# The head sums' reciprocal in the second attention, on ScalarE with a Newton step on VectorE

### What does this kernel compute?

```python
def _L1_xattn_ref(query, key, value, Wq_w, Wq_b, Wk_w, Wk_b, Wv_w, Wv_b, Wo_w, Wo_b):
    ...
    energy = jnp.einsum('bhqd,bhkd->bhqk', Qh, Kh) * scale
    attn = jax.nn.softmax(energy, axis=1)          # over the 16 heads
    out = jnp.einsum('bhqk,bhkd->bhqd', attn, Vh)
    out = out.transpose(0, 2, 1, 3).reshape(b, -1, D_MODEL)
    return out @ Wo_w.T + Wo_b
x = x + jnp.tanh(g_xattn[1]) * _L1_xattn_ref(_layernorm(x, axis=-1), ctx_1024, ctx_1024, ...)
```

### What does the change do?

The reciprocal on VectorE (`hsum` to `hsum`) is replaced by an estimate exp(-ln(sum)) in two ScalarE instructions (`estimate1`) and one Newton step in two VectorE instructions (`inverse1`): with r the estimate and s the sum, (s*r - 2)*r, which is minus the improved reciprocal. The minus is taken back where ScalarE copies the outputs (`scale=-1.0`). ScalarE issues the estimate of unit u-1 behind its first exponential of unit u, ahead of its next copy. VectorE's Newton step stands right ahead of the normalisation. `middle_k` moves on ScalarE to ahead of `split_q`, and `low_k` on VectorE to ahead of both halves of the normalisation. A table set with both the exponential and the logarithm is named at the start of the stage. GpSimd's `add_bias` waits on the same sum as before, in the new count of steps.

```diff
                     if L == 1:
-                        pool.wait_ge(s["sum1_step"], 6 * b + 5)
+                        pool.wait_ge(s["sum1_step"], 9 * b + 5)
...
+                def estimate1(u):
+
+                    act.wait_ge(s["sum1_step"], 9 * u + 5)
+                    act.activation(hpart[:, 0], hsum[:], ACT.Ln).then_inc(s["sum1_step"], 1)
+                    act.wait_ge(s["sum1_step"], 9 * u + 6)
+                    act.activation(hpart[:, 1], hpart[:, 0], ACT.Exp, scale=-1.0).then_inc(s["sum1_step"], 1)
+
                 def outputs1(b):
...
-                        e = act.activation(On[:, 2 * c:2 * c + 2], O[c][:], ACT.Copy)
+                        e = act.activation(On[:, 2 * c:2 * c + 2], O[c][:], ACT.Copy, scale=-1.0)
...
                     if later and not even:
+                        middle_k(b + 2, b % 2)
                         split_q(b + 2, b % 2, 0)
                     for k in range(HPH):
                         exp1(u, k)
+                        if u and k == 0:
+                            estimate1(u - 1)
                         if nearer and k + AHEAD1 < HPH:
                             copy1(u + 1, k + AHEAD1)
                         if later and even and k == 4:
                             split_k(b + 2, b % 2, 0)
-                        if later and not even and k == 1:
-                            middle_k(b + 2, b % 2)
...
                 elif L == 1:
+                    act.preload_act_table_set("natural_log_exp_and_others")
                     for k in range(HPH):
                         copy1(0, k)
                     for u in range(UNITS1):
                         unit1(u)
+                    estimate1(UNITS1 - 1)
                     outputs1(B - 1)
...
                 def sums1(u):
...
-                    dve.wait_ge(s["sum1_step"], 6 * u + 5)
-                    dve.reciprocal(hsum[:], hsum[:]).then_inc(s["sum1_step"], 1)
+
+                def inverse1(u):
+
+                    dve.wait_ge(s["sum1_step"], 9 * u + 7)
+                    dve.tensor_tensor(hpart[:, 2], hsum[:], hpart[:, 1], ALU.mult).then_inc(s["sum1_step"], 1)
+                    dve.wait_ge(s["sum1_step"], 9 * u + 8)
+                    dve.scalar_tensor_tensor(hsum[:], hpart[:, 2], 2.0, hpart[:, 1], ALU.subtract, ALU.mult).then_inc(s["sum1_step"], 1)
...
                     if later and not even:
                         rest_q(b + 2, b % 2)
-                    if before:
-                        normalise1(u - 1, 0)
-                    if later and not even:
                         low_k(b + 2, b % 2)
                     if before:
-                        normalise1(u - 1, 1)
+                        inverse1(u - 1)
+                        for half in range(2):
+                            normalise1(u - 1, half)
...
                     sums1(UNITS1 - 1)
+                    inverse1(UNITS1 - 1)
                     for half in range(2):
                         normalise1(UNITS1 - 1, half)
```

More of the change, by code:

```diff
@@ L2277, in sums1 @@
                 def sums1(u):
-                    dve.wait_ge(s["sum1_step"], 6 * u + 2)
+                    dve.wait_ge(s["sum1_step"], 9 * u + 2)
                     dve.tensor_tensor(hpart[:, 0:4], hpart[:, 0:4], hpart[:, 4:8], ALU.add).then_inc(s["sum1_step"], 1)
-                    dve.wait_ge(s["sum1_step"], 6 * u + 3)
+                    dve.wait_ge(s["sum1_step"], 9 * u + 3)
                     dve.tensor_tensor(hpart[:, 0:2], hpart[:, 0:2], hpart[:, 2:4], ALU.add).then_inc(s["sum1_step"], 1)
-                    dve.wait_ge(s["sum1_step"], 6 * u + 4)
+                    dve.wait_ge(s["sum1_step"], 9 * u + 4)
                     dve.tensor_tensor(hsum[:], hpart[:, 0], hpart[:, 1], ALU.add).then_inc(s["sum1_step"], 1)
-                    dve.wait_ge(s["sum1_step"], 6 * u + 5)
-                    dve.reciprocal(hsum[:], hsum[:]).then_inc(s["sum1_step"], 1)
+                def inverse1(u):
[3 more added lines that the diff above has]
+                    dve.scalar_tensor_tensor(hsum[:], hpart[:, 2], 2.0, hpart[:, 1], ALU.subtract, ALU.mult).then_inc(s["sum1_step"], 1)
                 def normalise1(u, half):
                     if half == 0:
-                        dve.wait_ge(s["sum1_step"], 6 * u + 6)
+                        dve.wait_ge(s["sum1_step"], 9 * u + 9)
                     hh = probs[u % PROB_RING][:, HPH * half:HPH * (half + 1)]
```

### What does the profiler show before the change?

The page is one execution under the profiler, slowest core; times in us unless marked ns, Lnnn a source line. Parts: engine busy times, 40 slices in busy tenths (PEclk is TensorE's granted clock), DMA queues, the critical chain, the costliest instruction groups (busy, mean ns, idle before and its releaser), DMA issues.

```text
span 1901.9 us, 30702 instructions
## 1 busy us (share of the span) xinstructions
PE 1558.9 (82%) x10686; PEld 1192.3 (63%) x10686; DVE 1241.1 (65%) x2782; ACT 937.2 (49%) x2055; POOL 300.9 (16%) x367
## 2 busy tenths in 40 slices
PE   4899873994788873588887999999969984799997
PEld 3666652873555542345554677788855543799997
DVE  6666648214899998766663444536359987577775
ACT  3455540323776742245554612223249971577775
POOL 2101101431121100111110000000012111243333
PEclk8899985996899987789998999999979995899999
DMA  8455244227564511635524100000167736422222
GB/s 165 61 75 84 41 147 169 42 34 148 106 104 93 89 54 47 78 47 73 73 35 172 76 1 1 0 1 1 45 78 98 114 71 256 161 39 40 43 39 28
DMA packets 86261, 144.10 MB, mean 76 GB/s; under 512 B 14031, under 2 KB 69767, under 8 KB 82937
## 3 DMA queue, kind: packets, MB, share of 16 engines
q1 hardware_dynamic: 66121, 102.76, 24.3%
q0 software_dynamic: 20016, 39.71, 13.6%
HBM read 75.50 MB, written 27.66 MB: 54 GB/s over the span
## 4 chain that ended last, share of the span: by engine, by line
PE 53%; DVE 25%; DMA 9%; issue 6%; ACT 5%; SPq 2%; POOL 0%; ACTq 0%; POOLq 0%; DVEq 0%
PE ps L1408 13%; PE ps L1512 7%; PE ps L1524 5%; DMA Qpack<-QP 5%; PE ps L1377 4%; DVE probs L2293 3%; PE ps L1048 2%; PE ps L1289 2%; PE ps L995 2%; SPq L525 2%; PE ps L904 2%; PE ps L986 2%; PE ps L1298 2%; DVE hpart L2274 2%; DVE nmax L2206 2%
## 5 line engine op out<-in xcount | busy, mean ns | idle before, releaser
L359 POOL DMA_DIRECT2D Kpack<-KP x192 | 101.1, 534 | 949.2 <-PE ps L1408 383.4
L1647 ACT ACTIVATE pT<-ps 128x512 f32<-128x512 f32 x256 | 151.8, 606 | 192.7 <-PE ps L989 98.9
L986 PE MATMUL ps<-Qpack,Kpack 99*128 99x256 bf16 (+1 forms) x768 | 166.1, 283 | 20.7 <-ACT pT L1652 8.0
L1512 PE MATMUL ps<-xgT,XNT 128*128 128x128 f32 x1248 | 146.9, 277 | 0.0
L1512 PEld LDWEIGHTS ps<-xgT,XNT 128*128 128x128 f32 x1248 | 144.0, 193 | 0.0
L955 PE MATMUL ps<-Kpack,Qpack 97*128 97x256 bf16 x512 | 103.4, 288 | 47.9 <-DMA Qpack<-QP 18.8
L2194 DVE CUSTOM_DVE_ANT_0 Vb<-ps,mask_bf 128x256 bf16<-128x256 f32 x256 | 94.9, 419 | 50.0 <-PE ps L955 49.9
L1652 ACT ACTIVATE pT<-ps,nmax 128x256 f32<-128x256 f32 x256 | 120.6, 532 | 11.9 <-DVE nmax L2206 11.4
L1408 PE MATMUL ps<-partB,h 128*128 128x512 f32 x512 | 121.1, 396 | 1.4 <-ACT xn L1904 1.4
L1408 PE MATMUL ps<-partA,h 128*128 128x512 f32 x512 | 120.4, 396 | 0.0
L2190 DVE TENSOR_REDUCE mx<-ps 128x2 f32<-128x512 f32 x128 | 84.6, 685 | 52.7 <-PE ps L955 51.9
(11 more groups left out here) (323 smaller groups left out, 3622.7 us busy)
## 6 DMA issues: line engine op xcount, KB each, us to landing
Kpack<-KP POOLq DMA_DIRECT2D x192, 128.0 KB, 5.2
Qpack<-QP SPq DMA_DIRECT2D x192, 128.0 KB, 6.9
w<-in_w SPq DMA_DIRECT2D x16, 1024.0 KB, 6.1
ctxT<-in_ctxT SPq DMA_DIRECT2D x32, 256.0 KB, 8.2
h_rows<-in_h SPq DMA_DIRECT2D x16, 512.0 KB, 7.8
h<-h_rows SPq DMA_DIRECT2D x2, 4096.0 KB, 22.1
wd<-in_wd SPq DMA_DIRECT2D x4, 1536.0 KB, 14.8
xn_rows<-xn SPq DMA_DIRECT2D x16, 256.0 KB, 2.5
```

The costliest lines, as they stand in the source:

```text
L359: eng.dma_start(Kpack[j][DH * k:DH * (k + 1)].rearrange("d (e f) t -> d e (f t)", f=HALF), KP[par][:, part]).then_inc(done, 16)
L986: mm = pe.matmul(A[h % ring][:, t], Kpack[par][0:rows, h, t * P:(t + 1) * P], Qpack[par][0:rows, h], start=True, stop=L != 0)
L1512: mm = pe.matmul(bank[:, f % 4 * P:(f % 4 + 1) * P], w1_tile[k % 2][:, c, f * P:(f + 1) * P], xgT3[k % 2][:, c], start=c == 0, stop=c == K ...
L1647: act.activation(pT[h % 8][:], A[h % 2][:], ACT.Exp).then_inc(s["exp_done"], 1)
```

### What were the times without the change?

| | |
|---|---|
| time, median of 3 runs | 1907.35 us (1907.02 to 1913.06) |
| the profiled execution | 1903.68 us, span 1901.9 us |
| PE busy | 1558.9 us (82%) |
| DVE busy | 1241.1 us (65%) |
| ACT busy | 937.2 us (49%) |
| POOL busy | 300.9 us (16%) |
| normalisations of the second attention | start from 491.2 to 722.6 us |

### What did the forecast say?

VectorE was taken to bound the second attention, busy 29.5 of every 30 us. 14 units times (1.7 wait + 0.86 Newton step - 1.75 reciprocal) gave 11.5 us, the last unit about even: 1919 us, range 1911 to 1928.

### Did it help?

Change in run time: +0.81%.

| | before | after |
|---|---|---|
| time, median of 8 runs each | 1911.0 us (1905.15 to 1915.75) | 1923.27 us (1918.16 to 1930.26) |
| span of the profiled execution | 1901.9 us | 1924.4 us |
| first to last head sum (start of the last add, unit 0 to unit 15) | 230.9 us | 244.9 us |

The change makes the kernel slower: the ratio is 1.0081, 95% interval 1.0060 to 1.0102, or about 15 us on 1911 (11 to 19 by the interval; the two medians are 12.3 us apart). The stretch between the first and the last head sum grew by 14.0 us, from 15.4 to 16.3 us for each of its 15 units.

The account below looks back on a forecast made before the run.

Parts of the forecast that it names:

- VectorE bounds the second attention: Steady part of the second attention: VectorE busy 29.5 of every 30 us, TensorE 25, ScalarE 21; its waits cost one for one.
- A wait of 1.7 us before the maxima in 14 units: VectorE behind the head sum: idle for logarithm and exponential (0.45 us each), copy (0.6) and handovers (0.2), the reciprocal's length.
- The two instructions of the Newton step on top: VectorE, each unit: two instructions on 256 elements, about 0.86 us with the handover, added to the wait.
- The forecast of 0.81 us more in each of 14 units: Second attention, 14 units with a wait: each grows by 1.7 + 0.86 - 1.75 us, 11.5 us in all.
- the last unit is about even: Last unit of the second attention: about no gain or loss, outside the 14 units with a wait.
- The time of 1919 us: Whole changed kernel: 1919 us, range 1911 to 1928; slower 0.86, within 0.3% 0.07, faster 0.07.
- the tables of ScalarE are not switched for each logarithm: ScalarE in the second attention: if tables were switched for each logarithm and exponential, the time would be over 1940 us.
- The rival in which the maxima do not wait: VectorE behind the sum: no wait, or one replacing another; 15 units save 0.9 us each, time 1894 us; faster given 0.07.

### Why was the prediction right?

The cause of the measured loss is that ScalarE does its instructions in order. The logarithm and exponential of the head sum were put ahead of a copy that VectorE needs right behind that sum, so VectorE waited 21.3 us in all (14 times about 1.5 us) in place of the reciprocals, and the Newton step came on top. With nothing but that copy put ahead of the logarithm, the ratio to the kernel before fell from 1.0081 to 1.0016 (0.9992 to 1.0041).

- That VectorE bounds the second attention, so that its work and its waits are paid one for one: held. The stretch from the first to the last head sum grew by 14.0 us while VectorE's busy time fell by 10.9 us and its idle time grew by 25.0 us. With the kernel before kept, and ScalarE alone made to wait for the sum and to compute two idle functions, the stretch was 233.1 us against 230.9 us and the ratio 1.0002 (0.9976 to 1.0028): VectorE had its reciprocal to do in that time.
- A wait of 1.7 us before the maxima in 14 units, for logarithm, exponential and the held copy: right in place and number, too long in size. Logarithm and exponential took 0.48 and 0.42 us, the copy 0.58 us, and they followed one another more closely than the estimate had them; the waits were mostly 1.42 or 1.50 us, at most 2.04 us, 21.3 us in all against 23.8 us. The maxima therefore did not start when they did before, as the prediction had it, but 0.2 to 0.3 us earlier behind the sum (1.84 or 1.92 us against 2.13) in most units.
- The two instructions of the Newton step on top, 0.86 us per unit: they measured 0.91 us from the start of the first to the normalisation. Without it the change took 1.0004 (0.9983 to 1.0024) of the time before, with the waits still at 22.5 us. There the wait had simply taken the reciprocal's place, and nothing was gained or lost.
- The forecast of 0.81 us more in each of 14 units: 14 times 0.81 is 11.3 us, where the prediction has 11.5 us. The stretch grew by 14.0 us, and the whole time by about 15 us by the ratio, 12.3 us by the medians. Two misses work against each other in it. In the units where nothing else changed the growth was 0.70 to 0.79 us, under the forecast, because the wait was shorter. The sum put nothing for late exponentials, for which VectorE now waits 3.3 us (1.3 us before), and four units grew by 1.37 to 1.67 us. In part, then, the closeness of the total is luck.
- That the last unit is about even: held. It has no maxima to wait for, and from the last but one to the last head sum the growth was 0.03 us.
- The time of 1919 us was counted from 1907.35 us, three executions of the kernel before; eight gave 1911.0 us. The forecast growth was 0.6%, the measured one 0.8% (0.6 to 1.0).
- That the tables of ScalarE are not switched for each logarithm, left as a risk: held. ScalarE loads a table once for the stage in either kernel, for 1.28 us: ahead of the first exponential before the change (470.93 us), ahead of the first copies in the changed kernel (465.21 us), and no load stands between there and the end of the stage. The Trainium skill's page "ScalarE: Activation LUTs", section "Table sets: the hidden batching unit", says that one set holds both exponential and logarithm, so that the two need one load; the trace agrees.
- The rival in which the maxima do not wait and 0.9 us is saved per unit, 13 us in all: with the copy put ahead of the logarithm a unit without any other hindrance was 0.80 us shorter, but over all units the kernel before was only matched (stretch 231.0 us against 230.9 us). VectorE still waited 5.5 us for the copy there, and GpSimd's addition of the output bias, which used to run beside the reciprocal, lengthened VectorE's instructions by about 4.4 us. With that addition cut to one column and the two pieces of the keys' split put back to their old places as well, 5.5 us of the stretch were saved, and the ratio was 0.9982 (0.9959 to 1.0005).

Moving the two pieces of the keys' split, the other part of the change, carried no loss that can be measured: put back, the ratio was 1.0090 (1.0060 to 1.0120). Outside the stretch from the first to the last sum the profiled executions differ by 8.5 us more; the lengths outside it scattered over all the kernels run, from 1668 to 1681 us, and what part of that the change causes stays open. The 14.0 us of the stretch lie between the 12.3 us of the medians and the 15 us of the ratio.

### What carries over to other kernels?

Before work is moved from a bound engine to one with room, look at what stands behind it in the order of the other engine, and at who waits for that: a dependent pair of 0.4 us instructions cost 1.5 us here because it held a copy that was ready to be made. An instruction taken off the bound engine is only a gain if that engine has independent work at that point; where the next instruction waits on the same round trip, its time comes back as idle time, and every extra instruction (here the Newton step) is a plain loss.
Put what the bound engine needs next ahead of the new work, and then look in the new trace for what the removed instruction had been hiding.

### What did the runs show of the hardware?

The reciprocal had hidden a contest between GpSimd and VectorE. In the kernel before, GpSimd's addition of two SBUF tiles ran beside the reciprocal eight times, and neither was slowed: the additions took 1.27 or 1.28 us, and all 16 reciprocals 1.752 to 1.754 us.

```profile
582.61 1.75 DVE L2286 RECIPROCAL hsum<-hsum 128x256 f32<-128x256 f32 x1
```

```profile
582.72 1.27 POOL L716 TENSOR_TENSOR X<-X,bog 128x512 f32<-128x512 f32 x1 [13.54 <-DVE hsum L2284]
```

Beside an instruction of VectorE with two SBUF operands the later of the two was lengthened: in the kernel with the copy put ahead, maxima took 1.36 to 1.48 us instead of 0.68, the Newton step's multiplication 0.83 us instead of 0.42, and both ended a little behind GpSimd's addition, which itself took 1.58 us instead of 1.27 where VectorE had begun first. Two additions of VectorE with one operand in PSUM, one behind the other, took 0.74 us beside it and 0.74 us without it. A pair of scalings, which read one SBUF tile and a number per partition, was lengthened too, from 0.73 to 1.68 us. The Trainium skill's page "SBUF — State Buffer", section "SBUF: two separate sides", says that VectorE and GpSimd share a pair of ports as an exclusive lock, which an instruction of VectorE with two SBUF inputs needs, and that whoever comes second is blocked for the whole instruction; the durations of the instructions with two SBUF operands agree with it.

A reciprocal of 256 elements in each partition took 1753 ns, an addition or multiplication of the same size 0.42 us, so a reciprocal costs as much as four of them.
